# Scores up to 42 tiles ahead in the last batch, a third bank for its last probability tiles, and routing pieces placed elsewhere

**Profile.** How to read it: one execution, slowest core, us unless ns; L and a number is a source line. 1 busy time by engine, 2 the same in 40 slices (tenths; PEclk the granted TensorE clock), 3 DMA queues, 4 the chain that set the end, 5 groups by cost and what they waited for, 6 DMA issues and landing times.

```text
span 823.5 us, 14470 instructions
## 1 busy us (share of the span) xinstructions
PE 789.6 (96%) x4704; PEld 445.7 (54%) x4704; DVE 586.7 (71%) x1400; ACT 487.2 (59%) x1104; POOL 333.9 (41%) x530
## 2 busy tenths in 40 slices
PE   7799999999999999999999998899999999999994
PEld 3433333333433433433433432399999998888893
DVE  2898888788878878878878789564787544446542
ACT  2376767777777777777777667644344434454341
POOL 3212214514514505505504402345565555557532
PEclk9999999999999999999999999999999999999997
DMA  4423123223223124124114135687666786666640
GB/s 145 117 67 111 36 82 92 79 84 97 77 75 108 60 80 115 60 76 128 54 46 123 61 134 209 231 351 234 228 225 222 283 336 232 224 234 211 240 144 4
DMA packets 62659, 117.64 MB, mean 143 GB/s; under 512 B 9775, under 2 KB 48435, under 8 KB 56051
## 3 DMA queue, kind: packets, MB, share of 16 engines
q1 hardware_dynamic: 57305, 102.02, 37.3%
q0 software_dynamic: 4992, 14.43, 5.0%
q10 hardware_dynamic: 288, 0.26, 0.1%
HBM read 78.54 MB, written 13.50 MB: 112 GB/s over the span
## 4 chain that ended last, share of the span: by engine, by line
PE 86%; DVE 6%; ACT 3%; issue 1%; SPq 1%; DMA 1%; POOL 0%; POOLq 0%; DVEq 0%; ACTq 0%
PE value_bank L596 14%; PE score_bank L582 13%; PE keyed_bank L589 11%; PE score_bank L823 8%; PE misc L833 8%; PE keyed_bank L823 7%; PE value_bank L833 7%; PE misc L535 6%; PE misc L544 3%; DVE row_max L1237 3%; ACT store L1043 2%; PE misc L554 2%; PE score_bank L813 1%; PE misc L530 1%; PE score_bank L930 1%
## 5 line engine op out<-in xcount | busy, mean ns | idle before, releaser
L1237 DVE TENSOR_REDUCE row_max<-score_bank 128x1 f32<-128x512 f32 x512 | 335.2, 680 | 76.6 <-PE score_bank L582 73.6
L1043 ACT ACTIVATE store<-keyed_bank 128x512 f32<-128x512 f32 x512 | 292.8, 599 | 135.7 <-PE keyed_bank L589 132.6
L582 PE MATMUL score_bank<-store 96*128 96x512 bf16 x512 | 194.7, 385 | 6.6 <-DVE row_max L1237 4.0
L589 PE MATMUL keyed_bank<-store 99*128 99x512 bf16 x512 | 194.1, 382 | 5.9 <-ACT store L1043 4.6
L582 PEld LDWEIGHTS score_bank<-store 96*128 96x128 bf16 x512 | 49.4, 97 | 156.2 <-DVE row_max L1237 115.7
L596 PE MATMUL value_bank<-store,values 128*32 128x512 f32 x992 | 132.1, 605 | 0.1
L589 PEld LDWEIGHTS keyed_bank<-store 99*128 99x128 bf16 x512 | 49.6, 98 | 90.0 <-ACT store L1043 61.1
L1095 ACT ACTIVATE store<-score_bank,wqkv_room 128x128 f32<-128x128 f32 x152 | 43.6, 376 | 63.2 <-PE score_bank L823 63.2
L1686 POOL TENSOR_TENSOR parts<-rest,parts 128x512 bf16<-128x512 f32 x32 | 37.0, 1158 | 102.6 <-ACT parts L1006 101.5
L833 PE MATMUL misc<-store 128*128 x304 | 68.8, 380 | 0.0
L1095 ACT ACTIVATE store<-keyed_bank,wqkv_room 128x128 f32<-128x128 f32 x128 | 36.4, 369 | 53.3 <-PE keyed_bank L823 53.3
(11 more groups left out here) (215 smaller groups left out, 1012.7 us busy)
## 6 DMA issues: line engine op xcount, KB each, us to landing
store<-w1t SPq DMA_DIRECT2D x26, 1024.0 KB, 6.3
store<-parts SPq DMA_DIRECT2D x190, 128.0 KB, 2.4
values<-w1t SPq DMA_DIRECT2D x13, 1024.0 KB, 4.9
store<-w2t SPq DMA_DIRECT2D x12, 1024.0 KB, 8.2
rows_dram<-rows SPq DMA_DIRECT2D x8, 1024.0 KB, 4.5
wqkv_room<-pack SPq DMA_DIRECT2D x39, 134.0 KB, 5.7
x_in<-x SPq DMA_DIRECT2D x8, 512.0 KB, 3.8
x_res<-x SPq DMA_DIRECT2D x8, 512.0 KB, 3.8
```

Of the source, the lines that this page charges most:

```text
L582: nc.tensor.matmul(score_bank[bank][:], QS[0:STACK, par, head, t * P:(t + 1) * P], KS[0:STACK, par, head, :], start=True, stop=True).then_ ...
L589: nc.tensor.matmul(keyed_bank[i % 2][:], KS[0:FULL, par, head, t * P:(t + 1) * P], QS[0:FULL, par, head, :], start=True, stop=True).then_i ...
L1043: nc.scalar.activation(probs[:, g % 2, j, c, :], keyed_bank[i % 2][:], ACT.Exp).then_inc(s_exp, 1)
L1237: nc.vector.reduce_max(row_max[:, k, i:i + 1], score_bank[score_place(i)[0]][:], AX).then_inc(s_rowmax, 1)
```

**Starting point.**

| | before |
|---|---|
| median of 3 runs | 823.74 us (823.71 to 825.29) |
| profiled execution, its own time | 825.24 us |
| its span in the trace | 823.5 us |
| TensorE busy | 789.6 us, 96% |
| VectorE busy | 586.7 us, 71% |
| ScalarE busy | 487.2 us, 59% |
| GpSimd busy | 333.9 us, 41% |
| chain that ended last | TensorE 86%, VectorE 6%, ScalarE 3%, issue 1%, DMA 1% |

**Computes.**

```python
x = x + _layernorm(attn(_layernorm(x), Wq, Wk, Wv))      # softmax(rope(q) rope(k)^T / 4) v, per batch
x = x + _layernorm(ffn(_layernorm(x), ...))
# ffn:
feats = x.reshape(-1, 256)                               # 4096 tokens
scores = feats @ centroids.T                             # 8 experts
expert = argmax(scores, axis=1); onehot = one_hot(expert, 8)
alpha = sigmoid(sum(feats * centroids[expert], -1, keepdims=True))
h = layernorm(feats) * gamma[e] + beta[e]
ys[e] = feats + relu(h @ W1[e].T + b1[e]) @ W2[e].T + b2[e]
y = einsum('te,etd->td', onehot, ys)
out = alpha * y + (1.0 - alpha) * feats
```

**Modification.** The score tiles run ahead by up to ten more, growing from tile 416 on (the middle of the seventh batch, which the code numbers six); the keyed tiles from 474 on go round three banks, the third being a score bank. In the last batch the jobs of the three engines stand at other places, two copies go from ScalarE to VectorE, and the statistics and norm of the first two gathered slots stand inside the batch.

```diff
+GROW_FROM, GROW = 64 * (BATCHES - 2) + 32, 10
+WIDE_FROM = 64 * (BATCHES - 1) + 26
 def scored(at):
-    return min(16 * UNITS, at + LEAD + min(32 - LEAD, at // TILES))
+    extra = min(GROW, max(0, at - GROW_FROM) // 3)
+    return min(16 * UNITS, at + LEAD + min(32 - LEAD, at // TILES) + extra)
...
+        def keyed_place(tile_no):
+            past = tile_no - WIDE_FROM
+            if past < 0:
+                return keyed_bank[tile_no % 2], 2
+            return (keyed_bank[0], keyed_bank[1], score_bank[2])[past % 3], 2 if past < 2 else 3
...
         def pe_keyed(pe, tile_no, i, par, group):
-            wait(pe, s_exp, tile_no - 1)
+            bank, back = keyed_place(tile_no)
+            if tile_no == WIDE_FROM:
+                pe.wait_ge(s_rowmax, 16 * UNITS)
+            wait(pe, s_exp, tile_no - back + 1)
...
         # pe_jobs, last batch: totals (4,0) -> (4,3); max job of group 2 (5,1) -> (2,2);
         # max job of group 3 (8,0) -> (6,1); out jobs (8,2) -> (9,0) and (12,2) -> (13,0)
-            if at == (13, 0) and last:
+            if at == (11, 0) and last:
                 pe_found(pe, 0, score_bank[1])
...
             for t in range(TILES):
                 pe.wait_ge(s_exp, 16 * UNITS - TILES + t + 1)
                 done = pe_values_sum(t, 1, 1, 3, last_bank)
+                if t == 1:
+                    pe_tok_t(pe, 0)
             done.then_inc(s_pv, 1)
-            pe_tok_t(pe, 0)
...
         # act_jobs
-                if at in ((14, 1), (14, 3)):
+                if at in ((14, 1), (14, 3)) and not last:
                     act_feats_t(act, b - 1, c // 2)
...
+        def dve_feats_t(dve, b, c):
+            dve.wait_ge(s_fT_ps, 2 * b + c + 1)
+            nc.vector.tensor_copy(featsT[:, c, :], misc[1 - c][:]).then_inc(s_fT, 1)
...
         # dve_between
+            if last and at in ((14, 1), (14, 3)):
+                dve_feats_t(dve, b - 1, c // 2)
+            if last and at in ((13, 3), (14, 0)):
+                dve_features(dve, (c + 1) % 4)
+            if last and at in ((14, 3), (15, 0)):
+                dve_tok(dve, (c + 1) % 4)
...
+            if last:
+                dve_early(dve, at)          # now the last of what stands at a place
...
         # dve_early: counts (4,2) -> (5,1)
-            if at == (8, 1):
+            if at == (7, 0):
                 dve_full(dve)
+            if at == (7, 1):
                 dve_places(dve)
-            if at == (8, 2):                # -> (7, 2): slots and slot_eq
-            if at == (8, 3):                # -> (7, 3): taken and experts
-            if at == (10, 2):               # -> (8, 0): hot
-            if at in ((11, 0), (11, 1), (11, 2), (12, 0)):
+            if at in ((8, 1), (8, 2), (8, 3), (9, 0)):
                 dve_place_hot(0, range(6 * i, 6 * i + 6))
-            if at == (13, 1):
+            if at == (11, 1):
                 dve_found(dve, 0, score_bank[1])
...
         # vector program, between the last batch and the slots
-            for n in range(2):
-                dve_features(dve, n)
-                dve_tok(dve, n)
...
         # pool_batch, last batch: the max parts of unit 4b+3 stand ahead of the norm's scale
```

More of the change, by code:

```diff
@@ L587, in pe_keyed @@
             head, t = 4 * group + i // TILES, i % TILES
-            wait(pe, s_exp, tile_no - 1)
-            nc.tensor.matmul(keyed_bank[i % 2][:], KS[0:FULL, par, head, t * P:(t + 1) * P],
+            bank, back = keyed_place(tile_no)
+            if tile_no == WIDE_FROM:
+                pe.wait_ge(s_rowmax, 16 * UNITS)
+            wait(pe, s_exp, tile_no - back + 1)
+            nc.tensor.matmul(bank[:], KS[0:FULL, par, head, t * P:(t + 1) * P],
                              QS[0:FULL, par, head, :], start=True, stop=True).then_inc(s_keyed, 1)
@@ L686, in pe_jobs @@
                 pe_max_job(pe, b, 1, 1)
-            if at == (4, 0) and last:
-                pe.wait_ge(s_attn, 4 * b - 1)
+            if at == (4, 3) and last:
+                pe.wait_ge(s_mrest, 4 * b + 3)
                 pe_totals(pe, 0, misc[0])
@@ L718, in pe_jobs @@
                 pe_out_job(pe, 4 * b - 1, 1)
[L719 to L723, removed]
+            if at == (2, 2) and last:
+                pe.wait_ge(s_attn, 4 * b - 1)
+                pe_max_job(pe, b, 2, 0)
+            if at == (5, 1) and not last:
+                pe.wait_ge(s_rest, 4 * (b + 1) + 2)
                 pe_max_job(pe, b, 2, 0)
@@ L737, in pe_jobs @@
                 pe_project(0, wk, 1, (1,))
-            if at == (8, 0) and last:
-                pe.wait_ge(s_mrest, 4 * b + 3)
+            if at == (6, 1) and last:
+                pe.wait_ge(s_counts, 2)
                 pe_max_job(pe, b, 3, 0)
-            if at == (8, 2):
+            if at == ((9, 0) if last else (8, 2)):
                 if last:
@@ L760, in pe_jobs @@
                 pe_values(0, 1, (1,))
-            if at == (12, 2):
+            if at == ((13, 0) if last else (12, 2)):
                 if first or last:
@@ L1042, in act_slot @@
                 act.wait_ge(s_keyed, 16 * u + i + 1)
-                nc.scalar.activation(probs[:, g % 2, j, c, :], keyed_bank[i % 2][:], ACT.Exp).then_inc(s_exp, 1)
+                nc.scalar.activation(probs[:, g % 2, j, c, :], keyed_place(16 * u + i)[0][:], ACT.Exp).then_inc(s_exp, 1)
                 act_jobs(act, b, par, s, c, first, last)
@@ L1255, in dve_between @@
             at = (s, c)
-            if last and at == (8, 1):
+            if last and at == (2, 3):
+                dve_max_part(dve, 4 * b + 2, 0, 0)
+            if last and at == (3, 0):
+                dve_max_rest(dve, 4 * b + 2, 0, 0)
+            if last and at == (6, 2):
                 dve_max_part(dve, 4 * b + 3, 1, 0)
                 dve_max_rest(dve, 4 * b + 3, 1, 0)
-            if last:
-                dve_early(dve, at)
+            if last and at in ((14, 1), (14, 3)):
[4 more added lines that the diff above has]
+                dve_tok(dve, (c + 1) % 4)
             if first and at == (2, 2):
@@ L1264, in dve_between @@
                 dve_max_rest(dve, 1, 1, 0)
-            if at in MAX_AT and not (last and s > 8) and not (first and s == 1):
+            if at in MAX_AT and not (last and s > 4) and not (first and s == 1):
                 g = s // 4
                 dve_max_part(dve, 4 * b + g + 1, (g + 1) % 2, MAX_BANK[g])
-            if at in MAX_REST_AT and not (last and s > 8) and not (first and s == 1):
+            if at in MAX_REST_AT and not (last and s > 4) and not (first and s == 1):
                 g = s // 4
                 dve_max_rest(dve, 4 * b + g + 1, (g + 1) % 2, MAX_BANK[g])
-            if at in INV_AT and not (first and s < 8):
+            if last and at in ((9, 1), (13, 1)):
                 dve_inv(dve, 4 * b + s // 4 - 2, OUT_BANK[s // 4])
-            if at in ATTN_AT and not (first and s < 8):
+            if last and at in ((9, 2), (13, 2)):
+                dve_attn(dve, 4 * b + s // 4 - 2, OUT_BANK[s // 4], par, s // 4 - 2)
+            if at in INV_AT and not (first and s < 8) and not (last and s > 8):
+                dve_inv(dve, 4 * b + s // 4 - 2, OUT_BANK[s // 4])
+            if at in ATTN_AT and not (first and s < 8) and not (last and s > 8):
                 w_par, w_group = (1 - par, 2 + s // 4) if s < 8 else (par, s // 4 - 2)
@@ L1431, in dve_early @@
                 dve_running(dve, 0)
-            if at == (4, 2):
+            if at == (5, 1):
                 dve_counts(dve)
-            if at == (8, 1):
+            if at == (7, 0):
                 dve_full(dve)
+            if at == (7, 1):
                 dve_places(dve)
-            if at == (8, 2):
+            if at == (7, 2):
                 dve.wait_ge(s_stack[0], 192 * BATCHES)
@@ L1441, in dve_early @@
                 dve_slot_eq(dve, 0)
-            if at == (8, 3):
+            if at == (7, 3):
                 step(dve, V.tensor_scalar(taken[:], slot_f[:, SPAN[0]], float(EARLY_SLOTS), None, ALU.is_lt))
                 dve_experts(dve, 0, full_end)
-            if at == (10, 2):
+            if at == (8, 0):
                 dve_hot(dve, 0)
-            if at == (10, 3):
+            if at == (8, 1):
                 V.tensor_scalar(slot_hot[0][:, :, 0, :], slot_hot[0][:, :, 2, :], cst[:, C_PART:C_PART + 1], None,
                                 ALU.mult).then_inc(s_hot_part, 1)
-            if at in ((11, 0), (11, 1), (11, 2), (12, 0)):
-                i = ((11, 0), (11, 1), (11, 2), (12, 0)).index(at)
+            if at in ((8, 1), (8, 2), (8, 3), (9, 0)):
+                i = ((8, 1), (8, 2), (8, 3), (9, 0)).index(at)
                 dve_place_hot(0, range(6 * i, 6 * i + 6))
@@ L1739, in pool_batch @@
             pool_max_parts(pool, 4 * b + 2, 0)
+            if last:
+                pool_max_parts(pool, 4 * b + 3, 1)
             if not first:
@@ L1747, in pool_batch @@
                 pool_residual(pool, b - 1)
-            pool_max_parts(pool, 4 * b + 3, 1)
```

(2 more changed lines are left out.)

**Estimate beforehand.** TensorE bounds the kernel except in the last batch, where VectorE sets the pace. 48.6 + 3.4 = 52 us against 55 wins 3 us; with the token transposes about 3.9 us, giving 819.8 us, range 817.3 to 823.2.

**Effect.** The edit cost 0.53% of the run time.

| | before | after |
|---|---|---|
| median | 825.08 us (6 runs, 823.71 to 825.29) | 829.31 us (6 runs, 828.78 to 829.98) |
| ratio | | 1.0053 (95% interval 1.0043 to 1.0064) |
| profiled execution, its own time | 825.24 us | 829.45 us |
| its span | 823.5 us | 827.4 us |
| TensorE, VectorE, ScalarE busy | 789.6, 586.7, 487.2 us | 791.6, 587.8, 486.6 us |

The account below looks back on a forecast made before the run.

Parts of the forecast that it names:

- a way to the other side: Last batch: VectorE waits in order for first gathers; one landing 5 us late stalls feature copies and TensorE, about 825 us.
- the stalls left in the last batch: 3 us allowed in the last batch, whose last 42 tiles follow ScalarE's exponentials at 0.60 us each.
- Ten score tiles moved into batch six are neutral for TensorE, and VectorE copes: Batch six, second half: TensorE gains 3.4 us, the last batch loses it; VectorE takes 6.8 us of row maxima, perhaps 0.5 us stalls.
- The last batch then costs 45.1 us of TensorE's work and 3 us of stalls, so 3 us are won: Last batch: 26.43 + 22.11 - 3.4 = 45.1 us; with stalls and moved tiles about 52 us against 55.
- The first token transposes between value sums hide most of 0.82 us: After the last batch: transposes between value sums hide most of TensorE's 0.82 us wait for ScalarE; total gain about 3.9 us.
- The rival: Last batch: gather 5 us late behind large weight loads, copies and TensorE stall, about 825 us; no chance of its own.
- within 0.2%: Whole kernel: time within 0.2% of the kernel before, chance 0.14.
- slower by over 0.2%: Whole kernel: time over 0.2% slower than the kernel before, chance 0.09.
- the weight loads that the forecast feared: Last batch: large weight loads fill the DMA engines while VectorE waits for the first gathers; one could land 5 us late.

**Why the prediction was wrong.**

The main cause of the measured loss is one dependence: VectorE waits in program order for the first two gathers (4.92 and 1.00 us), the feature copies that TensorE needs stand right behind, and TensorE's expert scores wait 4.4 us and then run at the lower clock. With only the gathers' statistics and norm put back behind the batch the kernel took 823.34 us, 0.15% faster than the kernel before instead of 0.53% slower; with only the copies given back to ScalarE it took 824.16 us.

The step that failed is thus the path on VectorE: the forecast of 819.8 us put nothing in its sum for the wait for the gathers, and named it only as a way to the other side. A second step failed in size, the stalls left in the last batch. Of the 9.5 us between forecast and result (829.31 us), 6.0 us are the stall (829.31 us against 823.34 us without it), about 2.2 us are gain that did not come, and 1.3 us lie in the kernel before, whose median was 823.74 us in the three runs that the forecast started from and 825.08 us in all six.

**Ten score tiles moved into batch six are neutral for TensorE, and VectorE copes: held.** From 445 to 475 us TensorE is busy 29.66 us of 30 (29.58 before), VectorE 27.65 us (23.28 before), and TensorE's only wait there is 0.2 us for a row maximum.

**The last batch then costs 45.1 us of TensorE's work and 3 us of stalls, so 3 us are won: failed, the stalls were put too low.** With the gathers' work back behind the batch, attention's last sums start at 528.2 us against 530.3 us, 2.1 us earlier, and the ratio of the times is worth 1.2 us. From 475 us to these sums the forecast had 52 us, of which 3.5 us were stalls and 48.5 us work, the moved tiles' 3.4 us included. The trace of that kernel has 53.2 us. TensorE idles 5.2 us of it, and 1.8 us more are hidden in the 24 products of the token list: these were put two slots earlier, caught up with VectorE's place tiles, and took 3.07 us instead of 1.29. So the stalls are 7.0 us, twice the forecast and no less than the 6.5 us before; only the work is less, 46.2 us against 48.9. Of the stalls 3.8 us are waits for ScalarE (2.6 us for exponentials, 1.2 us for its copies of the value sums), near the 3 us allowed for it. What was put at nothing in the last batch is VectorE: 1.1 us for row maxima and 1.8 us for the place tiles. Neither engine paces the batch alone: the longest stretch of one of them on the chain of waits there is ScalarE's, 504.99 to 510.60 us, exponentials and other jobs in turn. At 503 us, 479 exponentials had begun both before and after, so nothing was won by then. In the kernel before with the look-ahead alone, TensorE waits 4.5 us for exponentials instead of 3.1, and the time is 1.0013 of that before. Moving the products of the token list one slot later won 0.3 to 0.8 us, within the noise, since TensorE then waited 1.55 us for VectorE elsewhere. No run took the third bank or the new places of the other jobs alone, so what each of them gives stays open.

**The first token transposes between value sums hide most of 0.82 us: not separated from the rest.** No run undid it alone. With the gather work behind the batch, the first slot's first product of the routed layer (the hidden product) starts 4.79 us after the last value sums began (528.22 to 533.01 us), against 5.40 us before (530.32 to 535.72 us), so 0.6 us, which fits. Part goes again at the next hidden product: ScalarE waits for the packed parameters of the second slot, whose load took 6.66 us in the queue of weight loads.

**The rival, that a gather lands 5 us late, the copies stall TensorE and the time is about 825 us: this is what happened, and its risk was rated too low.** The 825 us fell into the forecast's "within 0.2%" (0.14), and what came out into "slower by over 0.2%" (0.09), although the rows were at hand. In the kernel before VectorE already idled 4.2 us for the same gather, from 523.8 to 527.95 us, harmlessly, behind the batch. The change made the list ready 4.4 us earlier (518.7 against 523.15 us), but the gather was issued only 3.45 us earlier (520.62 against 524.07 us), as GpSimd was still at its norm scale until 519.9 us, and its data was used only 1.1 us earlier (526.89 against 527.95 us). The first gather took 6.3 us from issue to use, against 3.9 us before. The traffic around it was not the weight loads that the forecast feared, but the 1 MB store of the rows and the other gathers. It was issued 0.75 us ahead of that store, and in the kernel before 2.0 us behind it, and from 520 to 530 us the DMA engines are 0.76 busy (0.59 before). Whether either of these lengthened it no run shows. VectorE came to the wait at 521.96 us, 1.8 us sooner than before. A wait that had existed before was thus moved ahead of work on the path, and was no shorter there.

The price in the forecast, 5.2 us (825 against 819.8), was near the measured 6.0 us, but in part by luck, as it left out the clock. The way from the expert scores to the first hidden product takes 10.1 us where most of it ran at the lower clock (530.41 to 540.51 us) and 7.0 us with the wait taken out (525.97 to 533.01 us); when the wait was filled with 38 transposes the clock stayed at 1.00 and the time fell to 1.0025 of the kernel before, 2.3 us less than with the idle wait. The sum closes: 4.4 us of wait and 3.1 us of clock make 7.5 us at the first hidden product, and 6.0 us at the end of the span, since without the stall TensorE waits about 1 us there, for ScalarE behind the load of packed parameters.

On the order in which the engines work: the source of the copies was there at 524.3 us, and VectorE ran them at 529.1 us, behind the statistics. TensorE too kept the order of its program: its next probability tile needed only exponentials that were over by 527.2 us, and ran at 531.4 us, behind the expert scores.

On the clock: the granted clock fell to 0.50 in the 4.4 us without work, and stayed at 1.00 when that time held transposes.

**What to carry to other kernels.**

Before a wait for a DMA is moved forward in an engine's program, find its length in the trace and look at what stands behind it in that order for somebody else: here the idle wait was free behind the batch (4.2 us) and no shorter inside it (4.92 us), and a list that was ready 4.4 us earlier brought the data only 1.1 us earlier, with GpSimd at its norm scale until 519.9 us and a gather of 6.3 us instead of 3.9 us in between. Move the wait or the work that others need from behind it, not both onto one engine. Read the granted clock behind an idle stretch of TensorE as well: here it was 0.50 for some 6 us of work, and cost 2 to 3 us on top of 4.4 us. When one engine is relieved in a stage, look at what else its stalls wait for: with the gathers' work behind the batch 3.8 of 7.0 us of stalls are for ScalarE, and 1.8 us are hidden in a group of matmuls.

**What the runs showed of the hardware.**

From 420 to 545 us the lower clock came once in these runs: in the kernel after, with TensorE's idle stretch of 4.4 us, on an engine that had been at 1.00 from 420 us on, and it lasted some 6 us of full work. With the shorter idle pieces of 0.6 to 1.55 us in the other runs the clock was 1.00 there.

A wait inside a run of small matmuls showed as busy time: the 24 products of the token list count 3.07 us busy where they run into place tiles that are still being written, and 1.29 us where all are there, and no wait is listed for them. Each product is recorded about 0.21 us long in both cases (means of 215 and 208 ns), so starts that lie 0.13 us apart instead of 0.05 us leave no gap. The sign of it here was a group's time that grew from 1.29 to 3.07 us at the same shape, count and granted clock (1.00).
